# A second FFN layer in passes of 256 tokens by a quarter of the columns, reciprocals on VectorE, and fewer waits on ScalarE, beside a recurrence on one Trainium2 chip

## The diff under test

A pass of the second layer takes 256 tokens by 256 columns (before: 128 tokens by 512 columns), still 64 passes of 104 steps. Each w2 tile now holds four hidden blocks of a quarter of the columns, 256 KB, in a ring of 4 (before: one block of half the columns, 128 KB, in a ring of 8), and is used by eight matmuls of 256 columns. A pass opens with a matmul of zeros over the whole bank and two bias matmuls. The DRAM copy of the signs is split in two tensors, the second in the order in which it is read. A pass's result is taken out in six pieces instead of five. 1/alpha comes from VectorE's reciprocal, nine instructions in the steps behind the maxima. The layer norm's aggregate is made in two halves that GpSimd joins with five small instructions more. ScalarE's separate waits in the sign and sigmoid work are gone or ride on an activation, with GpSimd waiting for the sign's store instead. Some placements move by a few steps.

```diff
-W2N = 8
+W2N = 4
...
 def place_ln(n):
-    st = place(DVE_FREE, LN_BASE[n], 9)
-    LN_LAST[n] = st[8] + (13 if n < 4 else 24)
-    ev = place(DVE_FREE, LN_LAST[n] + (12 if n < 4 else 18), NE)
+    st = place(DVE_FREE, LN_BASE[n], 10)
+    LN_LAST[n] = st[9] + (15 if n < 4 else 26)
+    ev = place(DVE_FREE, LN_LAST[n] + (11 if n < 4 else 16), NE)
...
-ABS_STEP = {2 * _c + _f: SIGN_STEP[16 * _c + 8 * _f + 7] + 2 for _c in range(HC) for _f in range(2)}
-AL_STEP = {_c: ABS_STEP[2 * _c + 1] + 20 for _c in range(HC)}
-
-ALV_STEPS = place(DVE_FREE, AL_STEP[HC - 1] + 20, 9)
-B1_STEP = ALV_STEPS[0] + 1
-B1E_STEP = place(DVE_FREE, ALV_STEPS[0] + 26, 1)[0]
+ABS_STEP = {2 * _c + _f: SIGN_STEP[16 * _c + 8 * _f + 7] + 8 for _c in range(HC) for _f in range(2)}
+AL_STEP = {_c: ABS_STEP[2 * _c + 1] + 18 for _c in range(HC)}
+
+ALV_STEPS = place(DVE_FREE, AL_STEP[HC - 1] + 20, 18)
+B1_STEP = ALV_STEPS[1] + 1
+B1E_STEP = place(DVE_FREE, ALV_STEPS[1] + 18, 1)[0]
 B1_DMA = B1E_STEP + 1
-B2_STEP = ALV_STEPS[8] + 2
+B2_STEP = ALV_STEPS[17] + 2
...
-    for _n in range(5):
+    for _n in range(6):
...
-W2_AT = {f2_step(n - W2N) + 3: n for n in range(W2N, NPS * HC, 2)}
+W2_AT = {f2_step(4 * (n - W2N) + 3) + 3: n for n in range(W2N, NPS * HC // 4)}
...
-    s_d = nc.dram_tensor("s_d", [HC, 128, 2048], BF16, kind="Internal").ap()
+    s1_d = nc.dram_tensor("s1_d", [HC, 128, D], BF16, kind="Internal").ap()
+    s2_d = nc.dram_tensor("s2_d", [4, HC // 4, 128, 4, 256], BF16, kind="Internal").ap()
...
+        mv2 = [sb(f"mv2{p}", 4) for p in range(2)]
         mvq = [sb(f"mvq{p}", 2) for p in range(2)]
+        dmq = sb("dmq", 1)
...
-        w2r = [sb(f"w2r{p}", 512, BF16) for p in range(W2N)]
+        w2r = [sb(f"w2r{p}", 1024, BF16) for p in range(W2N)]
...
+            def w2_of(n):
+
+                h, k4 = divmod(n, HC // 4)
+                return s2_d[h % 4, k4, :, :, :].rearrange("p c d -> p (c d)")
...
-                    sync.dma_start(out=s_d[c, :, 1024 * f:1024 * (f + 1)],
-                                   in_=stage[c % 2][:, 1024 * f:1024 * (f + 1)]).then_inc(s_ss[c % 2][f], 16)
+                    if f == 0:
+                        sync.dma_start(out=s1_d[c, :, :], in_=stage[c % 2][:, 0:1024]).then_inc(s_ss[c % 2][0], 16)
+                    else:
+                        sync.dma_start(out=s2_d[:, c // 4, :, c % 4, :].rearrange("q p d -> p q d"),
+                                       in_=stage[c % 2][:, 1024:2048].rearrange("p (q d) -> p q d", q=4)
+                                       ).then_inc(s_ss[c % 2][1], 16)
...
                 if t in W2_AT:
-                    for n in (W2_AT[t], W2_AT[t] + 1):
-                        c0 = 1024 + 512 * (n // (2 * HC) % 2)
-                        sync.wait_ge(s_f2, n - W2N + 1)
-                        sync.dma_start(out=w2r[n % W2N], in_=s_d[n % HC, :, c0:c0 + 512]).then_inc(s_w2[n % W2N], 16)
+                    n = W2_AT[t]
+                    sync.wait_ge(s_f2, 4 * (n - W2N + 1))
+                    sync.dma_start(out=w2r[n % W2N], in_=w2_of(n)).then_inc(s_w2[n % W2N], 16)
                 if t - 8 in Q_AT:
                     h = Q_AT[t - 8]
-                    f, s = divmod(h % 4, 2)
+                    i_, f = divmod(h, 4)
                     sync.wait_ge(s_q, h + 1)
-                    r0 = 256 * (h // 4) + 128 * s
-                    c0 = 512 * f
-                    sync.dma_start(out=q_d[r0:r0 + 128, c0:c0 + 512], in_=qb[s]).then_inc(s_qst[s], 16)
+                    sync.dma_start(out=q_d[256 * i_:256 * (i_ + 1), 256 * f:256 * (f + 1)].rearrange("(s p) d -> p s d", s=2),
+                                   in_=qb[h % 2].rearrange("p (s d) -> p s d", s=2)).then_inc(s_qst[h % 2], 16)
...
-                        sync.wait_ge(s_qst[jq % 2], 16 * (2 * (jq // 2) + f + 1))
+                        for e in range(2):
+                            sync.wait_ge(s_qst[e], 16 * (2 * (jq // 2) + f + 1))
...
-            for k in range(1):
-                i = gpsimd.tensor_scalar(out=veq, in0=mvq[0][:, 1:2], scalar1=1.0, scalar2=EPS,
-                                         op0=ALU.mult, op1=ALU.add)
-                i._wait_ge(s_agq, k + 1)
+            def deviation(n):
+
+                a, b = mv2[n % 2][:, 0:2], mv2[n % 2][:, 2:4]
+                gpsimd.wait_ge(s_agq, 2 * (n + 1))
+                gpsimd.tensor_tensor(out=mvq[n % 2], in0=a, in1=b, op=ALU.add).then_inc(s_jq, 1)
+                gpsimd.tensor_tensor(out=dmq, in0=a[:, 0:1], in1=b[:, 0:1], op=ALU.subtract).then_inc(s_jq, 1)
+                i = gpsimd.tensor_scalar(out=mvq[n % 2], in0=mvq[n % 2], scalar1=0.5, scalar2=0.0, op0=ALU.mult, op1=ALU.add)
+                i._wait_ge(s_jq, 5 * n + 2)
+                i.then_inc(s_jq, 1)
+                gpsimd.tensor_tensor(out=dmq, in0=dmq, in1=dmq, op=ALU.mult).then_inc(s_jq, 1)
+                i = gpsimd.tensor_scalar(out=dmq, in0=dmq, scalar1=0.25, scalar2=EPS, op0=ALU.mult, op1=ALU.add)
+                i._wait_ge(s_jq, 5 * n + 4)
+                i.then_inc(s_jq, 1)
+                i = gpsimd.tensor_tensor(out=veq, in0=mvq[n % 2][:, 1:2], in1=dmq, op=ALU.add)
+                i._wait_ge(s_jq, 5 * n + 5)
                 i.then_inc(s_vq, 1)
                 i = gpsimd.tensor_tensor(out=rsq, in0=veq, in1=cneg, op=ALU.pow)
-                i._wait_ge(s_vq, k + 1)
+                i._wait_ge(s_vq, n + 1)
                 i.then_inc(s_rq, 1)
+
+            deviation(0)
...
                 if t in ABS_AT:
                     c, f = divmod(ABS_AT[t], 2)
                     cs = raw[c % 4][:, 1024 * f:1024 * (f + 1)]
+                    gpsimd.wait_ge(s_ss[c % 2][f], 16 * (c // 2 + 1))
                     i = gpsimd.tensor_tensor(out=cs, in0=cs, in1=stage[c % 2][:, 1024 * f:1024 * (f + 1)], op=ALU.mult)
                     i._wait_ge(s_sg, 16 * c + 8 * (f + 1))
                     i.then_inc(s_ab, 1)
...
                 if t == B1_STEP:
                     gpsimd.wait_ge(s_c[8], 16)
-                    i = gpsimd.tensor_tensor(out=thb[:, 0:HC], in0=al1, in1=cone.to_broadcast([128, HC]), op=ALU.pow)
-                    i._wait_ge(s_alv, 1)
-                    i.then_inc(s_b1, 1)
                     i = gpsimd.tensor_tensor(out=b1_sb, in0=b1_sb, in1=thb[:, 0:HC], op=ALU.mult)
-                    i._wait_ge(s_b1, 1)
+                    i._wait_ge(s_rc, 1)
                     i.then_inc(s_b1, 1)
...
                 if t == B2_STEP:
                     gpsimd.wait_ge(s_c[9], 16)
-                    gpsimd.wait_ge(s_alv, 9)
                     for f in range(2):
                         cs = slice(512 * f, 512 * (f + 1))
-                        i = gpsimd.tensor_tensor(out=thb[0:3, :], in0=al2[0:3, cs], in1=cone[0:3, :].to_broadcast([3, 512]),
-                                                 op=ALU.pow)
-                        if f:
-                            i._wait_ge(s_b2, 2)
+                        i = gpsimd.tensor_tensor(out=b2_sb[0:3, cs], in0=b2_sb[0:3, cs], in1=zb[f][0:3, :], op=ALU.mult)
+                        i._wait_ge(s_rc, 5 + 4 * f)
                         i.then_inc(s_b2, 1)
-                        i = gpsimd.tensor_tensor(out=b2_sb[0:3, cs], in0=b2_sb[0:3, cs], in1=thb[0:3, :], op=ALU.mult)
-                        i._wait_ge(s_b2, 2 * f + 1)
-                        i.then_inc(s_b2, 1)
-                    thirds(b2_hi, b2_sb, s_b2, 4, 4)
-                if t in LN_AT and LN_AT[t][1] == 8:
+                    thirds(b2_hi, b2_sb, s_b2, 4, 2)
+                if t in LN_AT and LN_AT[t][1] == 9:
                     n = LN_AT[t][0]
-                    i = gpsimd.tensor_scalar(out=veq, in0=mvq[n % 2][:, 1:2], scalar1=1.0, scalar2=EPS,
-                                             op0=ALU.mult, op1=ALU.add)
-                    i._wait_ge(s_agq, n + 1)
-                    i.then_inc(s_vq, 1)
-                    i = gpsimd.tensor_tensor(out=rsq, in0=veq, in1=cneg, op=ALU.pow)
-                    i._wait_ge(s_vq, n + 1)
-                    i.then_inc(s_rq, 1)
+                    deviation(n)
...
                     h = Q_AT[t]
-                    i_, f, s = h // 4, h // 2 % 2, h % 2
+                    s = h % 2
                     gpsimd.wait_ge(s_th, 4 * h + 4)
                     if h >= 2:
-                        gpsimd.wait_ge(s_qst[s], 16 * (2 * i_ + f))
+                        gpsimd.wait_ge(s_qst[s], 16 * (h // 2))
...
-                elif i_ == 8:
-                    if n >= 3:
-                        vector.wait_ge(s_nq, c_nq(n - 1))
-                    i = vector.bn_aggr(out=mvq[n % 2], in_=stq)
-                    i._wait_ge(s_bsq, 8 * (n + 1))
+                elif i_ == 8 or i_ == 9:
+                    k = i_ - 8
+                    i = vector.bn_aggr(out=mv2[n % 2][:, 2 * k:2 * k + 2], in_=stq[:, 24 * k:24 * (k + 1)])
+                    i._wait_ge(s_bsq, 8 * n + 4 * (k + 1))
                     i.then_inc(s_agq, 1)
...
-            def evac(h, p):
```

(115 more changed lines are left out.)

## The computation

```python
def reference(x, A, W_B, b_B, W_C, b_C, w1, b1, w2, b2):   # x: [4, 8192, 1024], A: [1024]
    xn = layernorm(x)
    # recurrent branch
    Bx = xn @ W_B.T + b_B
    h = 0
    for t in range(8192):
        h = tanh(A * h + Bx[:, t]); hs[:, t] = h
    s = hs @ W_C.T + b_C
    # feed-forward branch, H = 4096, on the same xn
    # binarize(w) = mean(|w|, over its inputs) * sign(w)
    z = gelu(xn @ binarize(w1).T + b1)
    g = silu(z @ binarize(w2).T + b2)
    return x + s * g
```

## The kernel as it stood

| | |
|---|---|
| median of 3 runs (lowest, highest) | 3551.94 us (3542.93, 3553.17) |
| the profiled execution: its own time, the span shown | 3554.5 us, 3552.9 us |
| spans of the 8 cores | 3525.2 to 3552.9 us |
| busy: PE, PE weight load, DVE, ACT, POOL | 2286.6, 1147.6, 2926.0, 2711.0, 872.9 us |
| HBM read, written | 528.56 MB, 58.74 MB |

### Profiler output for the unedited kernel

The page is one execution under the profiler, slowest core; times in us unless marked ns, Lnnn a source line. Parts: engine busy times, 40 slices in busy tenths (PEclk is TensorE's granted clock), DMA queues, the critical chain, the costliest instruction groups (busy, mean ns, idle before and its releaser), DMA issues.

```text
span 3552.9 us, 88211 instructions; the slowest of 8 cores (3525.2 to 3552.9 us)
## 1 busy us (share of the span) xinstructions
PE 2286.6 (64%) x10857; PEld 1147.6 (32%) x10857; DVE 2926.0 (82%) x28225; ACT 2711.0 (76%) x27145; POOL 872.9 (25%) x495
## 2 busy tenths in 40 slices
PE   5666600466666667666766776777767777677753
PEld 3344300233333333333333333333333333333311
DVE  7888830788898898988888888888888888888887
ACT  7888830687888787888887888888877787877776
POOL 4654599312222222222111111111111111101110
PEclk9666755567887887788787888888977887877765
DMA  5454310247666665656655666676666666666551
GB/s 193 140 171 155 111 33 0 72 118 197 191 179 184 179 190 174 198 178 204 179 176 165 201 194 197 187 206 189 197 182 197 189 209 184 193 182 187 154 155 62
DMA packets 429904, 591.06 MB, mean 166 GB/s; under 512 B 48118, under 2 KB 310518, under 8 KB 425215
## 3 DMA queue, kind: packets, MB, share of 16 engines
q1 hardware_dynamic: 427948, 583.28, 54.1%
q0 software_dynamic: 1216, 2.11, 0.4%
q10 hardware_dynamic: 150, 0.02, 0.0%
HBM read 528.56 MB, written 58.74 MB: 165 GB/s over the span
## 4 chain that ended last, share of the span: by engine, by line
DVE 43%; ACT 31%; PE 10%; POOL 5%; DMA 5%; issue 4%; SPq 1%; ACTq 0%; DVEq 0%; POOLq 0%
DVE pk L845 32%; ACT pk L943 22%; POOL thb L654 5%; DVE pk L856 5%; DMA w2r<-s_d 5%; ACT stage L954 2%; ACT d L972 2%; PE pk L1162 2%; DVE stq L701 2%; PE pk L1136 2%; PE pk L1102 2%; ACT h_odd L988 1%; PE pk L1036 1%; ACT thb L997 1%; DVE zb L774 1%
## 5 line engine op out<-in xcount | busy, mean ns | idle before, releaser
L943 ACT ACTIVATE pk<-pk 128x3 f32<-128x3 f32 x24189 | 2367.1, 157 | 787.9 <-DVE pk L845 190.6
L845 DVE TENSOR_TENSOR_SCAN pk<-pk,d 128x6 f32<-128x6 f32 x24189 | 2524.3, 165 | 420.1 <-ACT pk L943 23.4
L1136 PE MATMUL pk<-xfT,w1r 128*128 128x256 bf16 x4096 | 680.4, 322 | 550.8 <-ACT h_odd L988 258.1
L1136 PEld LDWEIGHTS pk<-xfT,w1r 128*128 128x128 bf16 x4096 | 438.8, 112 | 770.3 <-issue 657.2
L856 DVE TENSOR_TENSOR pk<-pk,al 128x85 f32<-128x85 f32 (+1 forms) x1536 | 371.2, 242 | 159.8 <-PE pk L1143 159.6
L1162 PE MATMUL pk<-w2r,h_odd 128*128 128x512 bf16 x1024 | 347.2, 440 | 134.9 <-DMA w2r<-s_d 129.6
L1102 PE MATMUL pk<-xsT,wb_sb 128*128 128x256 bf16 x1984 | 340.8, 330 | 0.0
L691 POOL TENSOR_TENSOR raw<-raw 128x512 f32<-128x512 f32 x62 | 78.3, 1262 | 986.4 <-DVE raw L762 986.3
L683 POOL TENSOR_SCALAR thb<-thb 128x512 f32<-128x512 f32 x64 | 95.5, 1493 | 769.5 <-ACT thb L997 769.5
L673 POOL TENSOR_SCALAR xnq<-xq,mvq,rsq 128x1024 bf16<-128x1024 f32 x63 | 238.5, 3786 | 7.1 <-PE pk L1009 0.4
L1102 PEld LDWEIGHTS pk<-xsT,wb_sb 128*128 128x128 bf16 x1984 | 206.7, 115 | 97.3 <-issue 34.0
(11 more groups left out here) (103 smaller groups left out, 1946.1 us busy)
## 6 DMA issues: line engine op xcount, KB each, us to landing
w2r<-s_d SPq DMA_DIRECT2D x2048, 128.0 KB, 4.1
w1r<-s_d SPq DMA_DIRECT2D x512, 256.0 KB, 4.0
raw<-w SPq DMA_DIRECT2D x32, 1024.0 KB, 7.0
xq<-xp SPq DMA_DIRECT2D x32, 512.0 KB, 4.8
s_d<-stage SPq DMA_DIRECT2D x64, 256.0 KB, 3.0
xq<-xm SPq DMA_DIRECT2D x32, 512.0 KB, 5.5
q_d<-qb SPq DMA_DIRECT2D x64, 256.0 KB, 2.2
raw<-xm SPq DMA_DIRECT2D x32, 512.0 KB, 5.2
```

The source lines that it names most:

```text
L845: i = vector.tensor_tensor_scan(out=u_ps(w, bk, t % 8), data0=h_in, data1=d1s[:, sl, 2 * c0:2 * (c0 + n)], initial=0.0, op0=ALU.mult, op1= ...
L943: i = scalar.activation(out=h_out, in_=pairs(u_ps(w, bk, t % 8)), func=AF.Tanh)
L1136: i = tensor.matmul(out=f1_ps[g % 2], lhsT=w1r[g % 3][:, 128 * dc:128 * (dc + 1)], rhs=xfT[i_ % 2][:, 256 * dc:256 * (dc + 1)], start=(dc ...
```

## On the chip

Run time went down by 2.4%.

The changed kernel takes 3465.56 us (median of 4 runs, 3462.66 to 3468.66), the kernel before beside it 3552.41 us: a ratio of 0.9762, 95% interval 0.9743 to 0.9780, or 87 us less. The prediction was 3360 us with a range of 3338 to 3392, so 105 us of the forecast gain did not come.

What follows compares the result with a forecast made beforehand. The prediction took the ring of scan and tanh to bound the kernel, beside time in which a scan is held behind other work. Its sum was 3552 - 158 - 35 - 5 + 6 = 3360 us, range 3338 to 3392.

Steps and rivals of the forecast that it cites:

- The stop behind GpSimd's powers: Layer norm behind GpSimd's two 1/alpha2 powers: VectorE's alpha multiply and the scans wait 158.1 us; all 158 us taken off.
- The passes of 256 tokens: Second layer: half the w2 bytes in a quarter of the transfers, with a longer lead, ends most TensorE waits; 35 us less.
- the estimate from the rate of scans: Some 2900 us after the stop: mean 7.34 scans per us rising to 7.45 gives 43 us, taken as 35.
- the total of the wait: TensorE's waits for w2 tiles: 270 us in 274 pieces, of which little was said to reach the recurrence.
- The doubled weight loads: Second layer: 2048 more weight loads of about 105 ns could pass 215 us to the scans, giving 3609 us; slower had 0.02.
- fewer ScalarE waits over some 380 us may give 5 us: Sign stage, at 728 scans in 100 us: fewer waits on ScalarE may save 5 us.
- The 5 us themselves: Sign stage: the 5 us taken off the time for fewer ScalarE waits over some 380 us.
- Six microseconds were set aside for about 140 more VectorE instructions: VectorE: about 140 more small instructions put some 6 us on the path, added to the time.

## Review

### Why the prediction was wrong: a new wait closed a ring through the transfer queue

The main cause of the measured outcome: the change gained about 192 us in two places and lost 102 us in a third. The loss came when GpSimd was made to wait until the store of a sign tile had landed. That closed a ring (SP queue, store, GpSimd's product, TensorE's means, SP queue) with a turn of 16.6 us where a chunk had 12.4 us. With the sign stage's old waits put back and all else as changed, the kernel took 3363.3 us against 3465.6.

- **The stop behind GpSimd's powers was to give 158 us: right.** Two powers of 3x512 elements took 81.9 us each, and as GpSimd runs in order, the layer norm, TensorE and in the end the scan stood behind them. With only the reciprocals put into the kernel before, the time fell by 151 us, with an interval of 147 to 162. In the changed kernel's trace VectorE's eight reciprocals of 3x128 elements took 926 ns each, 7.4 us in all, and were spread over the steps.

- **The passes of 256 tokens were to give 35 us: right for the slowest core.** They halve the bytes of the second layer's weights and take them in 512 transfers instead of 2048. With them, with the small edits and moved steps that came with them, and with the sign stage's old waits, the kernel was 41 us faster than with the reciprocals alone (3363.3 against 3403.9 us). TensorE's wait for these tiles fell from 307.3 to 4.7 us on the slowest core, so only about an eighth of the wait had reached the time: the estimate from the rate of scans came near, and the total of the wait would have been far off. The scans agree: 2983 from 1200 to 1600 us against 2926 with the reciprocals alone. Two things lie under the 41 us. In the profiled runs the cores' spans lay 37 us apart with the reciprocals alone (3366.5 to 3403.3 us) and 13 us with the passes too (3349.7 to 3363.0), and the median core gained only some 26 us over the four runs; part of the gain is that no core falls behind any more. And some 7 us were lost again in the sign stage, where VectorE stood once until TensorE's transposes for the layer norm were done, behind means that TensorE now does first.

- **The doubled weight loads, feared at up to 215 us, cost nothing that shows.** Busy time of TensorE's weight loads rose from 1147.6 to 1401.6 us, yet between 600 us and the end of the changed kernel VectorE waited for TensorE's first-layer product 0.9 us in all and for the tanh 0.8 us:

```profile
DVE pk L864 <- PE pk L1159: 0.9, 3, 0.3
DVE pk L853 <- ACT pk L960: 0.8, 4, 0.3
```

- **The failed step: "fewer ScalarE waits over some 380 us may give 5 us" in the sign stage.** The prediction took 5 us off for ScalarE's separate waits; the edit to the waits measured +102 us. The waits that went were counted; those that came in their place were put at nothing. Two of ScalarE's waits looked two chunks back, and in the trace before ScalarE shows no idle time for them. In their place GpSimd waits for the store of the very chunk, and ScalarE's last sign for GpSimd's product of the chunk before. That the store stands behind a 1 MB load on the SP queue, and the load behind the means, could be read from the program before. In the changed kernel's trace SP waited 344.7 us for the means between 90 and 520 us, in the kernel before 70.2 us between 90 and 450:

```profile
SPq L494 <- PE pk L1132: 344.7, 26, 20.9
```

```profile
SPq L486 <- PE pk L1116: 70.2, 22, 8.5
```

- **The 5 us themselves were a fair size.** With the ring opened by the load's place alone, ScalarE's waits were still the few, and the kernel made 740 scans from 200 to 300 us; with the old waits it made 729. Over 380 us that is worth between 5 and 6 us (an estimate from these two counts). It did not show in the time, 3365.3 us with few waits against 3363.3 with the old ones: on every core one or two of ScalarE's signs stood for GpSimd's product, 6.8 to 12.1 us in all, which is enough to take back what the others gave.

- **Six microseconds were set aside for about 140 more VectorE instructions.** VectorE's busy time rose from 2926.0 to 2937.2 us; what of it reached the time was not measured alone.

- **It was the wait and the place in the queue together, and little of it the rows.** With only the load, and SP's wait for the means ahead of it, put behind the store, the kernel took 3365.3 us, although GpSimd was still made to wait for every store and idled 118.5 us for them. With the old waits the load stood ahead of the store as in the changed kernel, and the time was 3363.3 us. So either alone opens the ring. With the store in rows of 2 KB instead of 512 bytes (the columns then come out of order) and the ring left closed it took 3454.4 us: about 11 us of the 102. The second store's median time to landing was 6.6 us in the changed kernel and fell to 3.6 us once the load stood behind it, with the rows unchanged; in the kernel before the stores of both halves had a median of 3.0 us. So the store landed late since 1 MB went just ahead of it on the same queue. The Trainium skill ("DMA: Bandwidth & Descriptors", section "Queues, rings and completion order") says that SP owns one ring on each of the 16 DMA engines and that descriptors are consumed in ring order; by that rule, the descriptors of a store of 256 KB are taken up only behind those of the load ahead of it, and these landings, 6.6 us behind the load and 3.6 us ahead of it, agree.

- **The turn was long by more than one term.** The late landing is 6.6 - 3.6 = 3.0 us of the 16.6. TensorE's means are 7.2 us of it, at a granted clock of 0.50 behind 6.45 us of idling; at 1.00 the first half of them took 1.84 us where it took 3.54. Taking off either would leave a turn of over 13 us (an estimate from these figures), still above 12.4.

What stays open: of the two edits to the waits (GpSimd for the store, ScalarE's last sign for GpSimd), neither was undone alone. Putting the load behind the store also took SP's wait for the means from ahead of the store, and no run tells the two apart. The stop of 7 us at the transposes is read from traces, and no run took it away.
